# One tile in 64 of the message gathers moved from GpSimd's indirect DMA to row DMAs on SyncE

**Profiler page.** The page is one execution under the profiler, slowest core; times in us unless marked ns, Lnnn a source line. Parts: engine busy times, 40 slices in busy tenths (PEclk is TensorE's granted clock), DMA queues, the critical chain, the costliest instruction groups (busy, mean ns, idle before and its releaser), DMA issues. The chain is left out here.

```text
span 6566.5 us, 60301 instructions
## 1 busy us (share of the span) xinstructions
PE 3531.8 (54%) x11172; PEld 2654.7 (40%) x11173; DVE 2716.3 (41%) x6807; ACT 2017.0 (31%) x4828; POOL 4169.6 (63%) x4384
## 2 busy tenths in 40 slices
PE   3412555655565565656656556556534566666520
PEld 2311444444444444544444444444423344444310
DVE  8794333334533333533333343333355122222226
ACT  5101333333433333433333343333332111111100
POOL 0005777777577777277777727777744777777771
PEclk8655777777877777877777777777776888888755
DMA  1003333333333333233333323333324222222244
GB/s 54 0 0 112 105 105 104 105 104 93 111 105 105 104 104 105 77 107 105 105 105 105 104 79 105 105 105 105 104 65 126 37 42 42 42 42 42 42 108 153
DMA packets 322264, 569.27 MB, mean 87 GB/s; under 512 B 85192, under 2 KB 213616, under 8 KB 322016
## 3 DMA queue, kind: packets, MB, share of 16 engines
q0 software_dynamic: 189632, 431.11, 24.7%
q1 hardware_dynamic: 132512, 136.89, 6.3%
HBM read 487.05 MB, written 80.66 MB: 86 GB/s over the span
## 5 line engine op out<-in xcount | busy, mean ns | idle before, releaser
L965 POOL DMA_INDIRECT region<-gnn_table,gnn_idx x3136 | 2977.9, 950 | 1241.3 <-issue 954.8
L1078 PE MATMUL g_ps<-region,g_hot 128*128 x6656 | 2321.7, 525 | 1638.5 <-SPq L944 1603.2
L1078 PEld LDWEIGHTS g_ps<-region,g_hot 128*128 128x128 f32 x6656 | 1786.7, 275 | 2173.5 <-issue 1794.0
L1145 DVE TENSOR_TENSOR region<-region,g_ps 128x256 f32 x3328 | 1399.8, 421 | 2436.6 <-PE g_ps L1078 1984.5
L976 ACT ACTIVATE g_away<-iota_f,gnn_node 128x128 f32<-128x128 f32 x3328 | 1017.3, 388 | 2473.0 <-PE g_ps L1078 2459.9
L1469 POOL DMA_INDIRECT x_got<-gat_table,gat_idx x1024 | 981.1, 958 | 312.2 <-issue 312.2
L1530 PE MATMUL x_ps<-region 128*128 128x448 f32 x896 | 411.8, 620 | 385.4 <-ACT region L1580 380.3
L982 ACT ACTIVATE g_hot<-g_away 128x1024 f32<-128x1024 f32 x416 | 439.6, 1057 | 13.1
L1530 PEld LDWEIGHTS x_ps<-region 128*128 128x128 f32 x896 | 194.8, 221 | 589.5 <-ACT region L1580 399.9
L1633 DVE TENSOR_TENSOR x_e<-x_got,x_adst 128x128 f32<-128x128 f32 x32 | 9.7, 305 | 956.8 <-DMA x_got<-gat_table,gat_idx 956.8
L1542 PE MATMUL x_ps<-region 128*128 128x256 f32 x1568 | 344.5, 380 | 25.0 <-DVE region L1663 25.0
(11 more groups left out here) (346 smaller groups left out, 2036.8 us busy)
## 6 DMA issues: line engine op xcount, KB each, us to landing
region<-gnn_table,gnn_idx POOLq DMA_INDIRECT x3136, 2.8
gnn_table<-region SPq DMA_DIRECT2D x28, 896.0 KB, 4.4
y<-region SPq DMA_DIRECT2D x28, 896.0 KB, 4.2
region<-y SPq DMA_DIRECT2D x28, 896.0 KB, 11.5
x_got<-gat_table,gat_idx POOLq DMA_INDIRECT x1024, 2.4
res<-x_run SPq DMA_DIRECT2D x32, 384.0 KB, 2.7
region<-in_x SPq DMA_DIRECT2D x7, 896.0 KB, 10.3
a_xg<-in_x SPq DMA_DIRECT2D x7, 896.0 KB
```

Source lines behind the costliest of these rows:

```text
L965: gp.indirect_dma_start(out=got[:, n % GOT_RING, :], out_offset=None, in_=table, in_offset=bass.IndirectOffsetOnAxis(ap=t.gnn_idx[:, n:n + ...
L1078: last = nc.tensor.matmul(half(4 * k, j), hot[:, k, j, :], got[:, bass.ds(slot[j], 1), :].rearrange("p a b -> p (a b)"), start=True, stop= ...
L1145: ins = v.tensor_tensor(m, m, half(4 * k, j), ALU.add)
```

**Old kernel.**

| | us |
|---|---|
| median of 3 runs | 6559.76 (6558.5 to 6561.11) |
| the profiled execution | 6568.46, its span 6566.5 |
| GpSimd busy | 4169.6 (63%) |
| TensorE matmuls busy | 3531.8 (54%) |
| VectorE busy | 2716.3 (41%) |
| ScalarE busy | 2017.0 (31%) |

**Reference program.**

```python
for l in range(Wl.shape[0]):                      # 4 layers
    h_scaled = h * dinv                           # 6250 x 256
    msg = segment_sum(h_scaled[cols], rows, num_segments=n) * dinv   # 100,000 edges
    global_ctx = jnp.mean(h, axis=0) @ Wg[l] + bg[l]
    z = relu((h + msg) @ Wl[l] + bl[l] + global_ctx)
    mu, var = mean(z, -1), var(z, -1)
    h = (z - mu) * rsqrt(var + EPS) * gamma[l] + beta[l]
```

**Patch.** In the first 96 turns of a layer, the last of each 64 tiles is left out of GpSimd's stream. SyncE fetches it in the course of the eight turns of that group, 16 rows a turn: for each row it loads the row number from SBUF into a register and starts a DMA of that row. These tiles go to two slots of their own by turns (slots 63 and 64, a ring of 65), so the slot numbers are computed with four more small VectorE operations in place of one, and the counts that SyncE waits for at `gathered` are lowered by what is missing.

```diff
@@ constants
 GOT_RING = 64
+ROWWISE = TILES // GOT_RING
@@ list_cells, VectorE, once
-            v.tensor_scalar(t.gnn_slot[:, :], tile_i[0:1, 0:M], GOT_RING - 1, None, ALU.bitwise_and)
+            turn_i, second_i = slot_row(0), slot_row(1)
+            v.tensor_scalar(turn_i, tile_i[0:1, 0:M], int(math.log2(GOT_RING)), 1, ALU.logical_shift_right, ALU.bitwise_and)
+            ch.link(v.tensor_scalar(t.gnn_slot[:, :], tile_i[0:1, 0:M], GOT_RING - 1, None, ALU.bitwise_and))
+            ch.link(v.tensor_scalar(second_i, t.gnn_slot[:, :], float(GOT_RING - 1), None, ALU.is_equal))
+            ch.link(v.tensor_tensor(second_i, second_i, turn_i, ALU.mult))
+            v.tensor_tensor(t.gnn_slot[:, :], t.gnn_slot[:, :], second_i, ALU.add)
@@ gnn_layers
+    ROWS = P // RUNS
+    by_rows = lambda n: n % GOT_RING == GOT_RING - 1
+    missing = lambda l, q: sum(by_rows(n) for layer in range(l + 1) for p in range(q % SIGNALS, TURNS if layer < l else q + 1, SIGNALS)
+                               for n in range(p * CH, (p + 1) * CH))
-        got = second[:, 0:GOT_RING * D].rearrange("p (a b) -> p a b", b=D)
+        got = second[:, 0:(GOT_RING + 1) * D].rearrange("p (a b) -> p a b", b=D)
+        rowwise = [sem(f"rows_in{k}") for k in range(2)]
@@ SyncE
                 for q in range(TURNS):
+                    g, part = divmod(q, RUNS)
+                    if g < ROWWISE:
+                        if part == 0 and g > 1:
+                            m = (g - 2) * RUNS + RUNS - 1 + LEAD
+                            sp.wait_ge(summed[m % 2], SET + l * IT + m // 2 + 1)
+                        if part == 0 and g < 2 and l > 0:
+                            for k in range(2):
+                                sp.wait_ge(table_in[k], l * (16 * IN_HALF[k]))
+                        for p in range(part * ROWS, (part + 1) * ROWS):
+                            n = (g + 1) * GOT_RING - 1
+                            at = sp.value_load(t.gnn_idx[p:p + 1, n:n + 1], min_val=0, max_val=NP - 1)
+                            sp.dma_start(got[p:p + 1, GOT_RING - 1 + g % 2, :], table[bass.ds(at, 1), :]).then_inc(rowwise[g % 2], 16)
                     r = q % SIGNALS
-                    sp.wait_ge(gathered[r], (l * signals_of(r) + q // SIGNALS + 1) * (16 * CH))
+                    sp.wait_ge(gathered[r], (l * signals_of(r) + q // SIGNALS + 1) * (16 * CH) - 16 * missing(l, q))
+                    if part == RUNS - 1 and g < ROWWISE:
+                        sp.wait_ge(rowwise[g % 2], 16 * P * (l * len(range(g % 2, ROWWISE, 2)) + g // 2 + 1))
                     sp.sem_inc(landed, 1)
@@ GpSimd
                     for j in range(CH):
                         n = q * CH + j
+                        if by_rows(n):
+                            continue
                         gp.indirect_dma_start(
                             out=got[:, n % GOT_RING, :], out_offset=None, in_=table,
                             in_offset=bass.IndirectOffsetOnAxis(ap=t.gnn_idx[:, n:n + 1], axis=0)).then_inc(gathered[q % SIGNALS], 16)
```

More of the change, by code:

```diff
@@ L407, in list_cells @@
         need_i = take(M // CH, d=I32)
+        slot_rows = take(2, M, d=I32)
+        slot_row = lambda k: slot_rows[0:1, k, :]
         ident_h = take(P, d=F16, halves=2)
@@ L912, in gnn_layers @@
         landed = sem("landed")
+        rowwise = [sem(f"rows_in{k}") for k in range(2)]
         near = sb("near", [P, NB * P])
-        bounds = node_bounds(nc, t, c, sem, "g_", gat_list, near, second[:, GOT_RING * D:GOT_RING * D + GRP * P], t.whole_gat[:, :], t.whole_gat_i, ps[:, 1, 0:NB])
+        bounds = node_bounds(nc, t, c, sem, "g_", gat_list, near, second[:, (GOT_RING + 1) * D:(GOT_RING + 1) * D + GRP * P], t.whole_gat[:, :], t.whole_gat_i, ps[:, 1, 0:NB])
         attention_step, bounds_done = sem("attention_step"), sem("bounds_done")
@@ L1070, in sums @@
                         n = l * IT + i
-                        slot = load_values(nc, pe, t.gnn_slot[0:1, bass.ds(i * (2 * CH) + k * CH, CH)], GOT_RING - 1)
+                        slot = load_values(nc, pe, t.gnn_slot[0:1, bass.ds(i * (2 * CH) + k * CH, CH)], GOT_RING)
                         need = pe.value_load(t.gnn_need[0:1, bass.ds(i * 2 + k, 1)], min_val=SET + 1, max_val=SET + TURNS)
```

**Outcome.** The edit cost 60.4% of the run time.

The kernel after takes 10531.12 us (median of 6 runs, 10469.98 to 10533.56) against 6559.52 us, a ratio of 1.604 (95% interval 1.6005 to 1.6075). The forecast was 6503 us, faster than before; the kernel is 3972 us slower than before.

The account below looks back on a forecast made before the run. GpSimd's gather stream was taken to bound the message-sum stages, with SyncE's row work free under 0.62 us a row. 6560 - 60 (48 gathers) + 3 (VectorE operations) = 6503 us, range 6494 to 7100 us.

Parts of the forecast that it names:

- GpSimd's gathers bound the stage and each is worth 1.25 us: Four message-sum stages: GpSimd's gather stream sets the pace; 48 gathers fewer at 1.25 us each save 60 us.
- 3 for small VectorE operations: VectorE's slot numbers: three more small operations, once, add 3 us.
- small DMAs on SyncE are cheap: SyncE in the gather stages: small DMAs cost 0.25 to 0.38 us each to issue, with 0.04 us between them.
- a row costs about 0.5 us: SyncE, per fetched row: 0.49 us, or some 0.55 us with bounds check and register address, under the 0.62 us available.
- The term for load, check and address: SyncE, per row: register load at most 0.12 us, read from VectorE before L1145; check and address raise 0.49 to 0.55.
- The way to the other side: SyncE becomes the bound: serial row 0.75 us, 96 us a group against 80, about 7330 us; slower by over 0.2%: 0.44.

**Why the prediction was wrong.**

**The main cause.** SyncE fetches the moved tile row by row, and a row costs SyncE 1.25 us of its own serial time, where GpSimd's pace allows 63 x 1.25 / 128 = 0.62 us. A turn, eight tiles of 128 edges, now has sixteen rows on SyncE and takes 20.4 us in the trace in place of 10.0 us. The 384 turns with rows are longer by 384 x 10.4 = some 3990 us, which is the whole loss (10531 against 6560 us, 3972 us). With half the rows a turn the kernel took 6659 us, 10.3 us a turn: the loss follows the number of rows at 1.25 us each.

**That GpSimd's gathers bound the stage and each is worth 1.25 us: right.** With the 48 gathers gone and SyncE's DMAs reading rows whose numbers stood in the program, with no loads, the kernel took 6496.7 us, 62 us under before. The forecast had 57 us for this: 60 for the gathers, less 3 for small VectorE operations. These are four more and not three (VectorE ran 6811 instructions after 6807), and the first gather started 2 us later.

**That small DMAs on SyncE are cheap: right.** With their rows fixed, 6144 of them cost 0.30 us a row and delayed nothing. By register, with one unchecked load for 16 numbers, they cost 0.43 us a row and the kernel took 6499.7 us.

**That a row costs about 0.5 us: wrong, and this is the step that failed.** The term for load, check and address was 0.12 to 0.18 us. In the kernel after, load and check take 0.80 us of the row with the gaps behind them, and the DMA with its address 0.45 us. The term was read from VectorE, where eight numbers seemed to fit in under 1 us at 0.12 us each; but those eight come with one instruction, which lasts 0.60 us. On SyncE every number has a load of its own, from a partition of its own. With the loads and checks alone, no DMA, SyncE was occupied 0.56 us a row (the load 0.27 us of it), and the kernel still took 6497 us. Load, check, address and DMA run one after the other, so the parts add: 16 loads and checks first and the 16 DMAs after took 16.0 us a turn (9.0 + 6.9 from the halves measured apart) and 8857 us. Interleaved, as the change has them, each load lasts 0.50 us in place of 0.27 and each DMA 0.260 in place of 0.225; that, with 0.01 us of register operations, is 0.27 us a row more and accounts for the remaining 1675 us up to 10531. The bounds check is 0.28 us of the 1.25: with it left out the kernel took 8746 us.

**The way to the other side was named, but too small.** The prediction said that the parts might run one after the other at 0.75 us a row and end at 7330 us. The mechanism is the one that was measured; its size was 1.25 us. The range ended at 7100 us, under this rival's own time.

**What the trace of before would have told.** It has register loads with a check on TensorE's queue, one number to an instruction, and of eight numbers beside them. These lines are from the lists of the instructions of lines 1072 and 120 of the kernel before:

```profile
L1072 PEldq FUSED_REGOPS  x832: 51/101/165, 621.0 to 4855.0; - x167
L1072 PEldq TENSOR_LOAD <-gnn_need x416: 299/304/320, 621.1 to 4854.7; - x139
L1072 PEldq SEQ_ASSERT  x416: 18/18/28, 621.7 to 4855.3; - x139
...
L120 PEldq TENSOR_LOAD <-gnn_slot x416: 587/592/1402, 620.1 to 4853.9; - x139
```

One number took 0.304 us and eight 0.592 us. The 832 register operations are two kinds, 416 of 0.051 us ahead of the load and 416 of 0.151 us or more between load and assertion, as part of the check; the 101 is only the middle between them. A load of 0.304, a check of 0.151 and an assertion of 0.018, with a DMA of 0.33 and 0.04 us between, are 0.84 us a row, over the 0.62 us limit before any further gap is counted. From these rows the estimate would have been slower, at some 6560 + 48 x (128 x 0.84 - 80) = 7880 us.

The Trainium skill's page "DMA: Bandwidth & Descriptors", in "Latency and other measured facts", puts the floor of a `tensor_load` at about 600 ns and says that the compiler unrolls four times to amortize it. In these traces the load of a single register is under that floor, at 269 ns with no DMA before it and 496 ns behind one; the measurement decides. That a load has a price which is worth spreading agrees with the traces: sixteen numbers in one load took 1.16 us, 0.07 us each.

**What stays open.** Why a load behind a DMA start is dearer is not shown. That a row is being moved meanwhile is hardly the reason: with the loads first, a second load began before the last row had been moved in 69 turns, and took 0.26 to 0.28 us all the same. The load may wait for something else of that DMA: in the kernel after, a load right behind a DMA start took 0.496 us, and one with SyncE's signal between the two started 0.07 us later and took 0.433 us, so both ended some 0.55 us behind the DMA start. It is not the traffic of GpSimd's gathers, beside which the loads took 0.27 us when there were no row DMAs. And a DMA is not the only thing that makes a load dear: without row DMAs every load from partition 0 or 64 still took 0.43 us or more, why is open too. The 0.25 us a row between the instructions is six gaps of 0.03 to 0.05 us; 0.11 us of it went with the two instructions of the check.

**What to carry to other kernels.**

Work moved to an idle engine is free only if its serial time for one piece is under the budget of the engine that it relieves: work out both, here 1.25 us against 0.62 us, and list every register instruction of the queue, since the busy shares leave them out. Price a register load by the instruction and not by the number, and bring many numbers with one load from one partition. With that, and without the check, the row DMAs of this change fit (6499.7 us, with numbers that were not the edges' own). With a check for each number they would not, by my estimate: 8.1 + 16 x 0.28 = 12.6 us a turn, over GpSimd's 9.86. Laying the numbers of a tile out along one partition would make such a load usable, and was not tried.

**What the runs showed of the hardware that was not expected.**

- A register load on SyncE lasts 0.27 us among other loads and 0.50 us right behind a DMA start, with the same instructions in both orders; the DMA start is 0.225 us among its like and 0.260 us between loads. With no row DMA at all, the 96 loads from partitions 0 and 64 still lasted 0.43 us or more.
- A check of 0.17 us of instructions costs 0.28 us a row: the gaps beside its two instructions, up to 0.05 us each, go with it.
- 6144 DMAs of 1 KB beside the gathers delay nothing: the gathers kept their 1.25 us, and the kernel was 62 us faster.
- TensorE's granted clock, averaged over the whole execution, was 0.653 of full speed after and 0.739 before, in both between its two levels of 1.2 and 2.4 GHz; before each turn's matmuls it now sat idle some 14 us, as against 4 us. Its matmuls went from 525 to 537 ns in the mean, 67 us of busy time in all; it waited for SyncE at 384 turns, so this set nothing.
